# Sixteen-head cross-attention: scores with keys on the partitions, a separate maximum pass, and probabilities that are used without being turned

## The chip, the cores and the metric

The program runs on one core of one Trainium2 chip. The metric is the device time of one execution in microseconds (us). Three runs of the kernel before gave 4020.28, 4038.67 and 4040.84 us; their median, 4038.67 us, is the time before.

## The reference

Two layers follow one another, each an attention and a feed-forward block with residuals; the change lies in the first attention alone. For 8 batches of 512 queries (256 wide) and 1024 context rows (512 wide), with 16 heads of 64, one null key and one null value shared by all heads, it is

```python
scale = DH ** (-0.5)
q = _split_heads(jnp.einsum('bnd,df->bnf', x, Wq))
kv = jnp.einsum('bmc,cf->bmf', context, Wkv)
k, v = jnp.split(kv, 2, axis=-1)
k, v = (_split_heads(k), _split_heads(v))
k = jnp.concatenate((nk, k), axis=-2)        # nk, nv: the null key and value
v = jnp.concatenate((nv, v), axis=-2)
sim = jnp.einsum('bhid,bhjd->bhij', q * scale, k)
attn = jax.nn.softmax(sim, axis=-1)
out = jnp.einsum('bhij,bhjd->bhid', attn, v)
out = jnp.einsum('bnf,fd->bnd', out.transpose(0, 2, 1, 3).reshape(b, -1, INNER), Wout)
out = (out - mu) * jax.lax.rsqrt(var + EPS) * ln_scale + ln_bias
```

Its input is the layer-normed x, and its output is added to x. All is float32.

## The kernel before

`cross_attention_16` (L52) is the first of four functions that run one after the other; the others are not changed. It goes through 8 batches, and in a batch through 8 pairs of heads (`all_pairs`, L135; two pairs make a quad, which shares one load of the value weights). Every engine has its own program with the same loops, and semaphores set the order between them.

To keep float32 precision at the faster rate of the type fp32r, an operand is split into a leading part ("high") and the rest ("low"), and a product is made of three matmuls, high by high, high by low and low by high (`three`, L414). Keys (L436), queries (L448) and values (L458) are made in this way: 12 matmuls of 512 columns for each half of the keys, 6 of 512 columns for the queries of a pair, 96 of 256 columns for the values of a quad.

A pair is worked off in 8 steps (L556 to L580), one for each block of 128 queries and each of the two heads. In a step TensorE makes the scores of 128 queries on the partitions by 1024 keys (`scores`, L480: the 64 high rows and the 64 low rows of the keys are stacked on 128 partitions, so two matmuls for each 512 keys do). VectorE copies them out and takes the row maximum in one instruction (`maximum`, L713, L719). ScalarE makes the exponential with the maximum as bias and the row sum as a by-product (`exponent`, L635, L640). TensorE turns the 128x1024 probabilities in eight 128x128 transposes (`transposes`, L493, L500) into two PSUM banks, which ScalarE (L646) and VectorE (L729) copy to SBUF. When four steps have given half of the queries, TensorE multiplies with the values (`weighted_values`, L503, L516). These matmuls are 64 columns wide and put the two heads of the pair on the two halves of the PSUM partitions; those of the first half of the queries are spread over steps 4 to 7, those of the second half come behind the steps. The reciprocal denominators are spread to the turned form with four more transposes a half (`spread_norms`, L521, L529), and VectorE normalises (L785).

Keys, queries, values, scores, turned context and output take turns in two PSUM buffers of 1024 columns (`slot`, L207; the order is written out in the lists of L66 to L69). In the last pair of a batch the context and x of the next batch are turned (L420, L428), the null scores are made (L470), and the output product follows (L532, L539: 64 instructions of 256 columns on the whole array). GpSimd makes the high parts and splits the weights (L318 to L354), and finishes the layer norm of the output (L363).

Of the kernel before, what the change touches and what calls it, by code (L numbers as in the profile page):

```python
# [15 lines left out]
F32 = mybir.dt.float32  # L16
# [35 lines left out]
def cross_attention_16(nc, batches, x, ctx, Wq, Wkv, null_kv, Wout, ln_scale, ln_bias, x1):  # L52
# [3 lines left out]
    QUADS = PAIRS // 2  # L56
    STEPS = 8
    SCALE = DH ** -0.5
    LEAST = -3e38
# [4 lines left out]


    EVEN = ["S2", "K0'", "S3", "K1'", "S4", "Q'", "S5", "V0", "S6", "V1", "S7", "S0'", "S1'"]  # L66
    ODD = ["S2", "K0'", "S3", "K1'", "S4", "Q'", "S5", "S6", "S7", "S0'", "S1'"]
    LAST = ["S2", "C0", "S3", "C1", "S4", "C2", "S5", "C3", "S6", "X", "S7", "K0'", "K1'", "Q'", "OUT", "S0'", "S1'"]
    FINAL = [n for n in LAST if n[0] == "S" and n[-1] != "'"] + ["OUT"]  # L69
    TURNED = ["C0", "C1", "C2", "C3", "X"]  # L70
    HEAD = ["C0", "C1", "C2", "C3", "X", "K0'", "K1'", "Q'", "S0'", "S1'"]
    BANK0 = PAIRS * (STEPS + 2) + 1
    PER_QUAD = len(EVEN) + len(ODD)
    PER_BATCH = (QUADS - 1) * PER_QUAD + len(EVEN) + len(LAST)
    assert PER_QUAD % 2 == 0 and PER_BATCH % 2 == 0

    class At:

        def __init__(self, b, q, odd, last_quad, final):
            self.b, self.q, self.odd, self.final = b, q, odd, final
            self.last_quad, self.last = last_quad, last_quad and odd == 1
            self.more = not (self.last and final)

            self.after_batch = isinstance(q, int) and q == 0 and odd == 0 and not (isinstance(b, int) and b == 0)
            self.par = odd
            self.names = ((LAST if self.more else FINAL) if self.last else ODD) if odd else EVEN

        def even(self):  # L90
            return At(self.b, self.q, 0, self.last_quad, self.final)

        def next_quad(self):

            return (0 if self.last_quad else self.q + 1), self.b * QUADS + (self.q + 1)

        def slot(self, name):

            n = len(HEAD) + odd_offset(self.odd) + self.names.index(name)
            return n % 2, self.b * (PER_BATCH // 2) + self.q * (PER_QUAD // 2) + n // 2  # L100

        def before(self, name):

            n = len(HEAD) - len(LAST) + LAST.index(name)
            return n % 2, self.b * (PER_BATCH // 2) + n // 2

        def pair(self, plus=0):

            return self.b * PAIRS + self.q * 2 + (self.odd + plus)

        def step(self, s):

            return self.b * (PAIRS * STEPS) + self.q * (2 * STEPS) + (self.odd * STEPS + s)

        def half(self, h):

            return self.b * (PAIRS * 2) + self.q * 4 + (2 * self.odd + h)

        def bank0(self, s):


            return self.b * BANK0 + self.q * (2 * STEPS + 4) + (self.odd * (STEPS + 2) + s + 1)

        def bank0_norm(self, h):

            return self.b * BANK0 + self.q * (2 * STEPS + 4) + (self.odd * (STEPS + 2) + STEPS + 1 + h)

    def odd_offset(odd):
        return len(EVEN) if odd else 0

    def head_slot(name):
        n = HEAD.index(name)
        return n % 2, n // 2

    def all_pairs(eng, body):  # L135


        def quad(b, q, last_quad, final):
            body(At(b, q, 0, last_quad, final))
            body(At(b, q, 1, last_quad, final))  # L140

        def batch(b, final):
            quad(b, 0, False, final)
            with eng.Fori(1, QUADS - 1) as q:
                quad(b, q, False, final)
# [1938 lines left out]
```

## Time and profile before

| | |
|---|---|
| median of three runs | 4038.67 us |
| the profiled execution: span from the first to the last instruction | 4025.9 us |
| TensorE matmuls busy | 3578.4 us, 89% |
| VectorE busy | 2690.7 us, 67% |
| ScalarE busy | 1979.8 us, 49% |
| GpSimd busy | 1130.4 us, 28% |
| first attention, from the start to its last GpSimd addition | 2808.4 us |

The profile is of one execution. Its span leaves out what lies before the first and behind the last instruction; against the median of the runs that is 12.8 us. Busy time counts a matmul from its start until its result is written, so neighbours overlap in it, and what a matmul costs is read from the start of one to the start of the next. The first attention fills some 70% of the span; the page's slices 1 to 28 of 40 belong to it.

### The profile page before, as it was taken

How to read it: one execution, taken by the hardware profiler on the slowest of the kernel's cores; microseconds unless marked ns; L12 is line 12 of the kernel's file. 1: busy time of each engine (PE TensorE's matmuls, PEld its weight loads, DVE VectorE, ACT ScalarE, POOL GpSimd, SP SyncE). 2: the span in 40 equal slices, each digit the busy share in tenths (PEclk: the TensorE clock that was granted, in tenths of full speed). 3: DMA queues.
4: the chain of work that ended last, by engine and by line, in shares of the span. 5: the costliest groups of instructions: out<-in, count | busy, mean ns of one | idle time of the engine just before them, and what ended most of it. 6: DMA issues, size and time to landing. Idle time of an engine off the chain costs nothing. (4 is left out here: it accounts for less than half of the span.)

```text
span 4025.9 us, 69761 instructions
## 1 busy us (share of the span) xinstructions
PE 3578.4 (89%) x24306; PEld 2733.1 (68%) x24306; DVE 2690.7 (67%) x5148; ACT 1979.8 (49%) x3242; POOL 1130.4 (28%) x976
## 2 busy tenths in 40 slices
PE   7999999999999999999999999997454999999788
PEld 6777777777777777777777777775233666666577
DVE  5765767566566666657666666664786888888644
ACT  3444445344444434434444444443344888878422
POOL 3322322323233232323323323321012232232122
PEclk8999999999999999999999999999697999999899
DMA  2000001001000100100110010000112111111111
GB/s 77 23 29 29 18 29 35 14 23 39 29 15 29 35 23 14 43 25 14 38 34 15 14 43 24 14 24 22 62 47 84 33 53 42 57 52 37 44 42 32
DMA packets 173395, 136.79 MB, mean 34 GB/s; under 512 B 7136, under 2 KB 163168, under 8 KB 173152
## 3 DMA queue, kind: packets, MB, share of 16 engines
q1 hardware_dynamic: 173152, 133.62, 10.7%
q8 instruction: 144, 2.36, 0.2%
q14 instruction: 99, 0.81, 0.1%
HBM read 116.82 MB, written 16.78 MB: 33 GB/s over the span
## 5 line engine op out<-in xcount | busy, mean ns | idle before, releaser
L719 DVE CUSTOM_DVE_ANT_0 a_scored<-a_slot,a_zero 128x1024 f32<-128x1024 f32 x512 | 626.6, 1224 | 668.1 <-PE a_slot L489 652.3
L640 ACT ACTIVATE a_probs<-a_scored,a_bias 128x1024 f32<-128x1024 f32 x512 | 591.1, 1154 | 487.6 <-DVE a_bias L723 487.0
L500 PE MATMUL a_tb<-a_ident,a_probs 128*128 128x128 f32 x4096 | 559.9, 279 | 88.9 <-DVE a_pt L729 76.8
L500 PEld LDWEIGHTS a_tb<-a_ident,a_probs 128*128 128x128 f32 x4096 | 488.9, 144 | 182.0 <-DVE a_pt L729 88.1
L516 PE MATMUL a_pv<-a_pt,a_v 128*64 128x256 f32 x4096 | 531.1, 397 | 2.7 <-issue 2.7
L343 POOL TENSOR_SCALAR a_kst<-a_k_raw 128x1024 fp32r<-128x1024 f32 x128 | 132.2, 1051 | 1240.8 <-ACT a_k_raw L622 1240.8
L646 ACT COPY a_pt<-a_tb 128x512 f32<-128x512 f32 x512 | 298.8, 584 | 221.4 <-PE a_tb L500 219.7
L516 PEld LDWEIGHTS a_pv<-a_pt,a_v 128*64 128x64 f32 x4096 | 274.4, 139 | 162.5 <-issue 66.6
L729 DVE COPY a_pt<-a_tb 128x512 f32<-128x512 f32 x512 | 348.8, 681 | 40.3 <-PE a_tb L500 40.3
L1751 DVE CUSTOM_DVE_ANT_0 c_masked<-c_slot,c_penalty 128x1024 f32<-128x1024 f32 x256 | 312.6, 1221 | 32.1 <-PE c_slot L1590 28.0
L1669 ACT ACTIVATE c_probs<-c_masked,c_shift 128x1024 f32<-128x1024 f32 x256 | 295.1, 1153 | 46.0 <-DVE c_shift L1751 45.2
L416 PE MATMUL a_slot<-a_wvh,a_cTh 128*128 128x256 f32 x1024 | 295.3, 288 | 16.6 <-ACT a_q_raw L633 16.6
L1600 PEld LDWEIGHTS c_tb<-c_ident,c_probs 128*128 128x128 f32 x2048 | 221.5, 142 | 114.3 <-ACT c_probs L1669 53.1
L1600 PE MATMUL c_tb<-c_ident,c_probs 128*128 128x128 f32 x2048 | 283.6, 281 | 7.5 <-DVE c_pt L1758 6.7
L417 PE MATMUL a_slot<-a_wvl,a_cTh 128*128 128x256 f32 x1024 | 289.5, 283 | 0.0
L418 PE MATMUL a_slot<-a_wvh,a_cTl 128*128 128x256 f32 x1024 | 289.4, 283 | 0.0
L745 DVE TENSOR_TENSOR a_kst<-a_k_raw,a_kst 64x1024 fp32r<-64x1024 f32 x128 | 253.1, 1977 | 4.0
L1758 DVE COPY c_pt<-c_tb 128x512 f32<-128x512 f32 x256 | 176.7, 690 | 101.4 <-PE c_tb L1600 100.5
L489 PE MATMUL a_slot<-a_kst,a_qs0h 128*128 128x512 f32 x512 | 223.2, 436 | 18.2 <-issue 16.8
L489 PE MATMUL a_slot<-a_kst,a_qs1h 128*128 128x512 f32 x512 | 221.2, 432 | 10.3 <-ACT a_q_raw L633 9.4
L416 PEld LDWEIGHTS a_slot<-a_wvh,a_cTh 128*128 128x128 f32 x1024 | 195.8, 191 | 35.7 <-issue 35.7
L416 PE MATMUL a_slot<-a_cTh,a_wkh 128*128 128x512 f32 x512 | 214.5, 419 | 1.9 <-issue 1.9
(222 smaller groups left out, 7261.5 us busy)
## 6 DMA issues: line engine op xcount, KB each, us to landing
a_ctx_in<-in_ctx SPq DMA_DIRECT2D x32, 512.0 KB, 4.8
a_wk_raw<-in_L_xattn_Wkv SPq DMA_DIRECT2D x64, 256.0 KB, 2.7
a_wv_raw<-in_L_xattn_Wkv SPq DMA_DIRECT2D x32, 512.0 KB, 3.7
a_wq_raw<-in_L_xattn_Wq SPq DMA_DIRECT2D x64, 128.0 KB, 2.4
c_k_in<-in_ctx SPq DMA_DIRECT2D x16, 512.0 KB, 4.3
c_v<-in_ctx SPq DMA_DIRECT2D x16, 512.0 KB, 3.9
a_xn<-in_x SPq DMA_DIRECT2D x8, 512.0 KB, 4.3
a_xo<-in_x SPq DMA_DIRECT2D x8, 512.0 KB, 4.1
```

Of the source, the lines that this page charges most:

```text
L416: nc.tensor.matmul(out, a[0], b[0], start=start, stop=False)
L417: nc.tensor.matmul(out, a[0], b[1], start=False, stop=False)
L489: mm = nc.tensor.matmul(out[:, n * 512:(n + 1) * 512], qs[par][w][:, e, t * P:(t + 1) * P], kst[par][e][:, n * 512:(n + 1) * 512], start=( ...
L500: mm = nc.tensor.transpose(tb[k][:, j * P:(j + 1) * P], p[s % 2][:, m:m + P], ident[:, :])
L516: mm = nc.tensor.matmul(pv[h][e * DH:(e + 1) * DH, 0:HALF], v[:, k, col:col + DH], pt[h][:, e, k, :], start=(k == 0), stop=(k == MT - 1))
L640: nc.scalar.activation(p[s % 2][:, :], scored[s % 2][:, :], ACT.Exp, bias=bias[:, s:s + 1], scale=SCALE, accum_out=dsum[:, s:s + 1]).then_ ...
L646: nc.scalar.copy(pt[h][:, e, 0:4, t * P:(t + 1) * P], tb[0][:, :].rearrange("p (k q) -> p k q", k=4)).then_inc(tb_free[0], 1)
L719: nc.vector.tensor_tensor_reduce(scored[s % 2][:, :], src[:, :], zero[:, 0:1].to_broadcast([P, M]), 1.0, LEAST, ALU.add, ALU.max, rowmax[: ...
L729: nc.vector.tensor_copy(pt[h][:, e, 4:8, t * P:(t + 1) * P], tb[1][:, :].rearrange("p (k q) -> p k q", k=4)).then_inc(tb_free[1], 1)
L1600: mm = nc.tensor.transpose(tb[k][:, j * P:(j + 1) * P], p[s % 2][:, m:m + P], ident[:, :])
L1669: nc.scalar.activation(p[s % 2][:, :], masked[s % 2][:, :], ACT.Exp, bias=shift[:, s % 4:s % 4 + 1], scale=-1.0, accum_out=dsum[:, g, s // ...
L1751: nc.vector.tensor_tensor_reduce(masked[s % 2][:, :], slot[where[0]][:, :], penalty[:, :], 1.0, BIG, ALU.add, ALU.min, shift[:, s % 4:s % ...
```

## The change

The scores are made with the keys on the partitions and the queries along the free dimension, so that their exponentials already have the form in which the value product takes them. The functions `transposes`, `spread_norms`, `exponent` with its bias and its row sum, and both copies of the turned probabilities go.

- A pair has 8 blocks of 128 keys. `scores` makes a block for both heads and all 512 queries in 8 matmuls of 512 columns: three products of high and low parts, and a fourth that subtracts the maximum (`rows` holds the negative maximum of each query as a row). Each of them has 64 rows: head 0 on partitions 0 to 63, head 1 on 64 to 127, alternating, into two different PSUM banks.
- The maximum is found beforehand in a pass of its own, for the next pair: `look` makes scores of the high parts alone, queries on the partitions, 8 times two matmuls of 64 rows by 512 columns into one PSUM tile of two banks, `mx`; `maximum` reduces each to one column a head; `shifts` and `null_columns` combine them with the null scores; `turn_rows` turns the result into rows (four transposes).
- The exponential has neither bias nor row sum. GpSimd adds the 8 blocks of exponentials up (`add`, 7 additions of 128x1024 a pair), and `sums` adds over the partitions with ones on TensorE and leaves the denominators in the form in which they are needed. The null key's share comes in through one more matmul in `sums` and one in `weighted_values`.
- `weighted_values` makes a block's product for 512 queries at once, in 2 calls of 64 columns each where 4 calls of 256 columns stood.
- PSUM: two tiles of two banks for scores, one of two banks for `mx`, one bank for the value product, and one bank, `turn`, that all other fills (keys, queries, values, context, x, null scores, rows, sums, output) take one after the other. ScalarE copies the high part out of it, VectorE subtracts and writes the low part (`low`), both straight from PSUM; only then it is free.
- Context has four input buffers instead of two. The output product of a batch is made in pair 1 of the next batch. The 8 pairs of a batch stand written out, and the loop runs over batches. GpSimd keeps the splitting of weights and the layer norm's end.

New functions, cut to those that the next section speaks of; TensorE's loop over the pairs is cut behind `sums`, and what follows there is the rest of the same pieces (turned context, null scores, values, the second output half at k = 5, `queries` at k = 7):

```diff
+            def look(at, j, i):
+                n, t, par = i // QT, i % QT, j % 2
+                pe.wait_ge(hi_done, at.split(f"K{j}.{n}") + 1)
+                wait(pe, mx_free, at.pair(j) * CHUNKS + i)
+                for e in range(2):
+                    r = slice(e * DH, (e + 1) * DH)
+                    mm = nc.tensor.matmul(mx[:, e, :], qT[par][0][r, t * P:(t + 1) * P], kT[par][0][r, n * 512:(n + 1) * 512],
+                                          start=True, stop=True)
+                mm.then_inc(mx_full, 1)
...
+            def turn_rows(at, j):
+                pe.wait_ge(cols_done, at.pair(j) + 1)
+                acquire(at, f"R{j}")
+                for t in range(QT):
+                    mm = nc.tensor.transpose(turn[:, t * P:(t + 1) * P], cols[:, t, :, :].rearrange("p e d -> p (e d)"),
+                                             ident[:, :])
+                mm.then_inc(turn_full, 1)
...
+            def scores(at, j, k):
+                i, par, m = k % 2, j % 2, slice(k * P, (k + 1) * P)
+                if k == 0:
+                    pe.wait_ge(turn_free, at.place(f"R{j}") + 1)
+                wait(pe, exp_done, at.block(j, k) - 1)
+                for n, (a, b) in enumerate(((kT[par][0], qT[par][0]), (kT[par][0], qT[par][1]), (kT[par][1], qT[par][0]),
+                                            (None, rows[par]))):
                     for e in range(2):
+                        r = slice(e * DH, (e + 1) * DH)
+                        left = shift_rows[r, :] if a is None else a[r, m]
+                        mm = nc.tensor.matmul(st[i][:, e, :], left, b[r, :], start=(n == 0), stop=(n == 3))
+                mm.then_inc(st_full, 1)
...
+            def weighted_values(at, j, k):
+                par = j % 2
+                pe.wait_ge(exp_done, at.block(j, k) + 1)
+                if k == 0:
+                    quad = j // 2
+                    pe.wait_ge(turn_free, at.place(f"V{quad}.3") + 1)
+                    wait(pe, pvs_done, at.pair(j))
+                    nc.tensor.matmul(pv[:, :], v0_rows[:, :], rows[par][:, :], start=True, stop=False, skip_group_check=True)
+                for e in range(2):
+                    col = par * P + e * DH
+                    mm = nc.tensor.matmul(pv[e * DH:(e + 1) * DH, :], v[(j // 2) % 2][:, k, col:col + DH], p[:, k % RING, e, :],
+                                          start=False, stop=(k == BLOCKS - 1), skip_group_check=True)
+                mm.then_inc(pv_done, 1)
...
+            def sums(at, j):
+                par = j % 2
+                pe.wait_ge(sum_done, at.pair(j) * ADDS + ADDS)
+                acquire(at, f"D{j}")
+                nc.tensor.matmul(turn[:, :], sum_rows[:, :], rows[par][:, :], start=True, stop=False, skip_group_check=True)
+                for e in range(2):
+                    mm = nc.tensor.matmul(turn[e * DH:(e + 1) * DH, :], ones[:, :], total[par][:, e, :],
+                                          start=False, stop=True, skip_group_check=True)
+                mm.then_inc(turn_full, 1)
...
+                for j in range(PAIRS):
+                    follows = j < 7 or at.more
+                    nxt = j + 1
+                    quad, i = j // 2 + 1, 2 * (j % 2)
+                    for k in range(BLOCKS):
+                        if k < BLOCKS - 1:
+                            scores(at, j, k + 1)
+                        elif follows:
+                            scores(at, nxt, 0)
+                        if follows:
+                            if k == 0:
+                                if j == 7:
+                                    pe.wait_ge(turn_free, at.place("C7+") + 1)
+                                keys(at, nxt, 0)
+                            if k == 1:
+                                look(at, nxt, 0)
+                                keys(at, nxt, 1)
+                            if k in (2, 3, 4):
+                                look(at, nxt, 2 * k - 2)
+                        if j == 6 and at.more:
+                            if k == 2:
+                                turn_x(at, "X0+", at.b + 1)
+                            if k in (3, 4, 5):
+                                turn_context(at, f"C{2 * k - 6}+", at.b + 1)
+                            if k == 7:
+                                turn_context(at, "C7+", at.b + 1)
+                        elif j == 7 and at.more:
+                            if k in (3, 4, 5):
+                                values(at, 4, k - 3)
+                        elif j < 6:
+                            if k == 3:
+                                values(at, quad, i)
+                            if k == 4 and j == 1 and at.before:
+                                output(at, "O0", at.b - 1)
+                            if k == 5:
+                                values(at, quad, i + 1)
+                        if k == 6 and follows:
+                            turn_rows(at, nxt)
+                        weighted_values(at, j, k)
+                        if follows:
+                            if k == 1:
+                                look(at, nxt, 1)
+                            if k in (2, 3, 4):
+                                look(at, nxt, 2 * k - 1)
+                        if k == 1 and (j or at.before):
+                            sums(at, j - 1)
...
+            def add(at, j, k):
+                par = j % 2
+                pool.wait_ge(exp_done, at.block(j, k) + 1)
+                if k == 1:
+                    if j == 0 and at.before:
+                        pool.wait_ge(turn_full, at.place("K1.0"))
+                    elif j >= 2 or at.before:
+                        pool.wait_ge(turn_full, at.place(f"D{j - 2}") + 1)
+                    before = p[:, 0, :, :]
+                else:
+                    pool.wait_ge(sum_done, at.pair(j) * ADDS + (k - 1))
+                    before = total[par][:, :, :]
+                nc.gpsimd.tensor_tensor(total[par][:, :, :], before, p[:, k % RING, :, :], ALU.add).then_inc(sum_done, 1)
...
+            def exponent(at, j, k):
+                act.wait_ge(st_full, at.block(j, k) + 1)
+                wait(act, pv_done, at.block(j, k) - (RING - 1))
+                back = k - RING
+                if back >= 0:
+                    act.wait_ge(sum_done, at.pair(j) * ADDS + max(back, 1))
+                elif not (isinstance(at.b, int) and at.b == 0 and j == 0):
+                    act.wait_ge(sum_done, at.pair(j - 1) * ADDS + (back + BLOCKS))
+                nc.scalar.activation(p[:, k % RING, :, :], st[k % 2][:, :, :], ACT.Exp, scale=SCALE).then_inc(exp_done, 1)
...
+            def store_sums(at, j):
+                filled(at, f"D{j}")
+                wait(act, rden_done, at.pair(j))
+                nc.scalar.copy(den[:, :], turn[:, :]).then_inc(turn_free, 1)
...
+            def store_pv(at, j):
+                act.wait_ge(pv_done, at.block(j, BLOCKS - 1) + 1)
+                wait(act, norm_done, at.pair(j) - 1)
+                nc.scalar.copy(pvs[j % 2][:, :], pv[:, :]).then_inc(pvs_done, 1)
...
+            def low(at, name, dst, src, hi):
+                dve.wait_ge(hi_done, at.split(name) + 1)
+                nc.vector.tensor_tensor(dst, src, hi.bitcast(F32), ALU.subtract).then_inc(turn_free, 1)
...
+            def maximum(at, j, i):
+                dve.wait_ge(mx_full, at.pair(j) * CHUNKS + (i + 1))
+                nc.vector.tensor_reduce(most[:, i // QT, i % QT, :], mx[:, :, :], AX_X, ALU.max).then_inc(mx_free, 1)
...
+            def normalise(at, j):
+                n = at.pair(j)
+                dve.wait_ge(turn_free, at.place(f"D{j}") + 1)
+                wait(dve, norm_done, n)
+                nc.vector.reciprocal(rden[:, :], den[:, :]).then_inc(rden_done, 1)
+                dve.wait_ge(rden_done, n + 1)
+                dve.wait_ge(pvs_done, n + 1)
+                nc.vector.tensor_tensor(oT[:, j % PAIRS, :], pvs[j % 2][:, :], rden[:, :], ALU.mult).then_inc(norm_done, 1)
```

## Rows read from the trace of the kernel before

**Rows 1.** The page: busy time by engine, and the granted clock by slices.
```profile
PE 3578.4 (89%) x24306; PEld 2733.1 (68%) x24306; DVE 2690.7 (67%) x5148; ACT 1979.8 (49%) x3242; POOL 1130.4 (28%) x976
...
PEclk8999999999999999999999999999697999999899
```
**Rows 2.** Stretches of one batch each: start:end, length, busy us and (instructions) by engine.
```profile
369.90:716.00 346.10, 327.70 (x2097) 257.86 (x2097) 225.22 (x441) 158.03 (x270) 104.08 (x83) 0.97 0.09 27
716.00:1063.00 347.00, 326.23 (x2099) 256.94 (x2098) 225.95 (x441) 157.92 (x270) 104.90 (x83) 0.98 0.08 27
```
**Rows 3.** Whom TensorE waited for in the first of these stretches: total us, times, longest.
```profile
PE a_tb L500 <- DVE a_pt L729: 9.5, 4, 3.0
PE a_slot L416 <- ACT a_q_raw L633: 2.2, 4, 0.6
```
**Rows 4.** TensorE in order of time inside a pair: start us, us, engine, line, operation.
```profile
1007.89 0.28 PE L417 MATMUL a_slot<-a_wvl,a_cTh 128*128 128x256 f32 x1
1008.01 0.28 PE L418 MATMUL a_slot<-a_wvh,a_cTl 128*128 128x256 f32 x1
...
1011.37 0.39 PE L489 MATMUL a_slot<-a_kst,a_qs1l 128*128 128x512 f32 x1
1011.60 0.40 PE L489 MATMUL a_slot<-a_kst,a_qs1h 128*128 128x512 f32 x1
...
1012.07 1.04 PE L500 MATMUL a_tb<-a_ident,a_probs 128*128 128x128 f32 x8
1013.04 1.08 PE L516 MATMUL a_pv<-a_pt,a_v 128*64 128x256 f32 x8
1014.05 0.50 PE L489 MATMUL a_slot<-a_kst,a_qs1h 128*128 128x512 f32 x1
1014.39 0.40 PE L489 MATMUL a_slot<-a_kst,a_qs1l 128*128 128x512 f32 x1
```
**Rows 5.** The same view in a step without a value product.
```profile
1436.63 1.03 PE L500 MATMUL a_tb<-a_ident,a_probs 128*128 128x128 f32 x8
1437.42 0.49 PE L416 MATMUL a_slot<-a_cTh,a_wkh 128*128 128x512 f32 x1
```
**Rows 6.** The same view: weight loads of TensorE, and the last output product.
```profile
1022.83 0.19 PEld L489 LDWEIGHTS a_slot<-a_kst,a_qs1l 128*128 128x128 f32 x1
...
1023.20 0.88 PEld L500 LDWEIGHTS a_tb<-a_ident,a_probs 128*128 128x128 f32 x8 [0.18 <-ACT a_rb L657]
...
2781.43 14.05 PE L539 MATMUL a_slot<-a_wout,a_oT 128*128 128x256 f32 x64 [1.82 <-DVE a_oT L795]
```
**Rows 7.** VectorE, groups by line: xcount | busy us, mean ns of one.
```profile
L1234 DVE TENSOR_REDUCE b_hmax<-b_h 128x1 f32<-128x1024 f32 x32 | 39.0, 1220 | 1.1
L790 DVE TENSOR_TENSOR a_tmp<-a_pv,a_rb 128x256 f32<-128x256 f32 x128 | 54.3, 424 | 173.5 <-ACT a_rb L657 173.5
L829 DVE TENSOR_TENSOR a_cTl<-a_k_raw,a_cTh 128x1024 fp32r<-128x1024 f32 x16 | 19.5, 1220 | 3.3 <-POOL a_cTh L354 3.3
L774 DVE RECIPROCAL a_rden<-a_den 128x4 f32<-128x4 f32 x128 | 22.8, 178 | 4.4
L1766 DVE RECIPROCAL c_rden<-c_dsum 128x8 f32<-128x8 f32 x32 | 6.2, 193 | 0.0
```
**Rows 8.** One VectorE line with two SBUF inputs: minimum, median and maximum ns.
```profile
L745 DVE TENSOR_TENSOR a_kst<-a_k_raw,a_kst x128: 1211/1515/3254, 37.5 to 2736.8; 64x1024 fp32r<-64x1024 f32 x128
```
**Rows 9.** ScalarE, copies out of PSUM, groups by line.
```profile
L646 ACT COPY a_pt<-a_tb 128x512 f32<-128x512 f32 x512 | 298.8, 584 | 221.4 <-PE a_tb L500 219.7
...
L687 ACT COPY a_v<-a_slot 128x1024 f32<-128x1024 f32 x64 | 65.0, 1016 | 283.7 <-PE a_slot L418 283.7
```
**Rows 10.** GpSimd, additions of 128x1024, groups by line.
```profile
L369 POOL TENSOR_TENSOR a_xn<-a_xn,a_lnw 128x1024 f32<-128x1024 f32 x8 | 20.8, 2598 | 0.6
L373 POOL TENSOR_TENSOR a_xo<-a_xn,a_xo 128x1024 f32<-128x1024 f32 x8 | 18.9, 2368 | 1.2 <-POOL a_xn L369 1.0
```
**Rows 11.** In order of time: the first scores, and the last addition of this part.
```profile
42.99 0.76 PE L489 MATMUL a_slot<-a_kst,a_qs0h 128*128 128x512 f32 x1 [3.92 <-issue]
...
2806.09 2.34 POOL L373 TENSOR_TENSOR a_xo<-a_xn,a_xo 128x1024 f32<-128x1024 f32 x1
```

More of the change, by code:

```diff
@@ L128, in odd_offset @@
[L128 to L145, printed above, removed]
[L146 to L147 removed]
+    OPEN = [f"C{i}" for i in range(8)] + ["X0", "X1", "Q0", "K0.0", "K0.1", "N0", "V0.0", "V0.1", "V0.2", "R0", "V0.3", "Q1"]
@@ new lines, in cross_attention_16, with __init__, place, count @@
+    class At:
+        def __init__(self, b, first, last):
+            self.b, self.first, self.last = b, first, last
+            self.before, self.more = not first, not last
+            self.names = OPEN + FIRST if first else MIDDLE if not last else LAST + END
+        def place(self, name, kinds=ALL):
+            def count(names):
+                return sum(f[0] in kinds for f in names)
+            if self.first:
+                return count(self.names[:self.names.index(name)])
+            if name in self.names:
+                b, n = self.b, count(self.names[:self.names.index(name)])
+            else:
+                b, n = self.b - 1, count(MIDDLE[:MIDDLE.index(of_next(name))])
+            return b * count(MIDDLE) + (count(OPEN) + count(FIRST) - count(MIDDLE) + n)
+        def split(self, name):
+            return self.place(name, SPLIT)
+        def pair(self, j):
+            return self.b * PAIRS + j
+        def block(self, j, k):
+            return self.b * (PAIRS * BLOCKS) + (j * BLOCKS + k)
@@ L460, in values, with queries @@
+            def queries(at, j):
+                pe.wait_ge(wq_split, at.pair(j) * 2 + 2)
+                acquire(at, f"Q{j}")
+                for c in range(DC):
+                    mm = three(turn[:, :], [w[:, c, :] for w in wq], [t[:, c, :] for t in xT], c == 0, c == DC - 1)
+                mm.then_inc(turn_full, 1)
+            def values(at, quad, i):
                 if i == 0:
-                    pe.wait_ge(wv_split, quad * 2 + 2)
-                out = acquire(where)
-                for t in range(4):
-                    m = (4 * i + t) * P
+                    pe.wait_ge(wv_split, (at.b * 4 + quad) * 2 + 2)
+                acquire(at, f"V{quad}.{i}")
+                for t in range(2):
+                    m = (2 * i + t) * P
@@ L532, in output @@
-            def output(at):
-                where = at.slot("OUT")
-                out = acquire(where)
-                pe.wait_ge(norm_done, at.half(2))
-                for t in range(QT):
+                mm.then_inc(turn_full, 1)
+            def look(at, j, i):
[7 more added lines that the diff above has]
+                mm.then_inc(mx_full, 1)
```

1013 lines of the change are left out of this document (469 added, 544 removed).

## The prediction, made before the changed kernel ran

> **What bounds the kernel now.** I read the page's busy shares first, then the stretch of one batch, then whom TensorE waits for, then TensorE in order of time. TensorE is the busiest engine at 89% [rows 1], and inside the first attention it stands higher: one batch takes 346 to 347 us, of which it is busy 326 to 328, VectorE 225, ScalarE 158, GpSimd 104, at a granted clock of 0.97 to 0.98 [rows 2]. So a batch is about as long as TensorE's own list, plus pauses that are mostly too short to show as idle time: its longest wait in a batch is 9.5 us, on VectorE's copy of turned probabilities [rows 3]. The reader should see that only a shorter TensorE list, or fewer pauses in it, can shorten a batch; 1 us a batch is 8 us of the program.
>
> **Prices on TensorE**, from start to start. A 512-column fp32r matmul takes 0.23 us (1011.37 to 1011.60), a 256-column one 0.12 (1007.89 to 1008.01) [rows 4]. Eight transposes take 0.79 us when a whole-array matmul follows [rows 5]. A float32 instruction of 256 columns on the whole array takes 14.05/64 = 0.22 us [rows 6]. The value product's eight instructions of that length take 1.01 us (1013.04 to 1014.05) [rows 4], not 1.76: the two 64-column halves run side by side, four slots of 0.22, and 0.13 is left over. Going there and back costs more: the eight transposes ahead of it take 0.97 instead of 0.79, and the first scores behind it 0.34 instead of 0.23. That is 0.18 + 0.13 + 0.11 = 0.42 us for a visit to the split array, 0.2 for each change of form. The Trainium skill (TensorEngine Tiling (Array Packing), Key Properties) says that a change of tiling mode, other than of the tile, drains TensorE. The trace agrees with these 0.2 us; by the rule every change between whole array, two row halves and two column halves pays, without it only those at the column halves.
>
> **The list before, per pair** (per batch times 8): scores 32 x 0.23 = 7.4; transposes 8 x 0.79 = 6.3; value product 64 instructions, two at a time, 32 x 0.22 = 7.0; keys 24 x 0.23 = 5.5; queries 6 x 0.23 = 1.4; values 48 x 0.12 = 5.8; eight transposes for the norms 0.8: 34.2, or 273 a batch. With the output 64 x 0.22 = 14, forty transposes of context and x 4 and the null scores 3 it is 294. Five visits a pair at 0.42 are 17. The remaining 347 - 294 - 17 = 36 us are waits.
>
> **The list after.** Removed a pair: the transposes, 6.3, and the norms', 0.8. Added: looks 8 x 0.23 = 1.8; rows, four transposes, 0.4; sums 0.23 + two float32 slots of 512 columns at 0.44 = 1.1; the null value's matmul 0.2. The value product keeps its columns (16 calls of 512 for 32 of 256). Scores are 64 matmuls of 64 rows. If the two heads' row halves run side by side as the column halves do, they are 32 slots and stay at 7.4, and a look is one slot. This is the one price that no row shows; it lies between 0.23 and 0.46 us for two matmuls. I take 0.23, because the nearest rows, the column halves, overlap fully, and two weight loads fit into a slot: one is 0.19 us long, but eight come in 0.88, one every 0.11 [rows 6]. The Trainium skill (TensorE: Matmul & The Clock Gate, Part 3) says that matmuls in different row groups run concurrently, starting some 4 ns apart; no row here shows it, and by it the sum is this one. So a pair is 30.6 us, a batch 245 + 21 = 266.
>
> Changes of form: along the eight blocks of an ordinary pair I count 25 (scores and looks in rows, keys, values, queries, rows and the first of sums whole, products in columns; six of them in block 1). At 0.2 they are 5 us a pair, 40 a batch, for 17 before. Bounds 0.1 and 0.3: 20 and 60 a batch.
>
> Waits after: `mx` has one buffer, so from one look to the next pass its result, 0.39 us behind its start [rows 4], a reduction of 1.22 [rows 7] and two hand-overs of some 0.05: 1.7 us. TensorE does 1.5 between looks 2 and 3 and between 6 and 7 (one product with its visit), and 1.2 between 3 and 4 and between 5 and 6 (one block of scores): 2 x 0.2 + 2 x 0.5 = 1.4 us a pair. `turn` has one buffer too: after queries, ScalarE's copy of 0.58 [rows 9] and VectorE's subtraction, 0.7 for 512 columns (0.42 for 256, 1.04 ns for each more) [rows 7], with 0.3 around them make 1.6, while only scores, 1.1, stand ahead of the next keys: 0.4; rows to scores 0.2. So 2.0 a pair, 16 a batch, and 4 for pairs 6 and 7, where turned context and values crowd into `turn`: 20. Bounds: 10, and the 36 of before.
>
> Together 266 + 40 + 20 = 326 us a batch against 347: -21, or -168 in eight.
>
> **What lies beside.** ScalarE: 8 exponentials out of PSUM at the 1.02 of an equal copy [rows 9] and 8 copies of 0.58 are 13 us of a pair's 41; each exponential has a whole block of TensorE's work, over 3 us, ahead of its use. VectorE: 8 x 1.22, about four subtractions of 0.7, the product 0.7 and a reciprocal of 512 columns, 0.7 at one element in 1.04 ns or 2.1 by the slope from four to eight columns, 15 ns [rows 7]: under 18 a pair, and nothing waits for the reciprocal within the pair. GpSimd: 7 additions of 2.37 to 2.60 [rows 10], 17 to 18, beside at most the 13 that it has now (104/8): 31 of 41. It may fall behind by three blocks, as four buffers hold exponentials, and `sums` asks for its last addition about two blocks later. DMAs move by whole blocks and stay early.
>
> **Head and tail.** The first scores started at 42.99 us [rows 11]. With all fills through one bank (ten turned pieces of 0.44 + 0.58 + 0.7 us, keys and queries one by one, eight looks of 1.7, rows, values) I reach about 75. Twelve of these 32 are value matmuls that the batch's sum has already; 20 remain. At the end the last denominators stand ahead of the output: copy, reciprocal, product, some 5. So +25.
>
> -168 + 25 = -143: the span of 4025.9 becomes 3883, and 4038.67 becomes about 3895 us.
>
> **Rivals.**
> - The row halves don't overlap, so the change does not do what it counts on: 256 + 64 slots of a batch double, +320 x 0.23 = 74 us, less the 16 of waits that they cover: 384 a batch, +37 x 8 + 25 = +321, 4360 us. It decides from 143/(8 x 320) = 0.06 more for a slot, that is from 0.29 us. For it: no row has 64-row matmuls. Against: the column halves.
> - A change of form costs 0.4, because both sides of it refill: +40 a batch, 366, +19 x 8 + 25 = +177, 4215 us. For it: the whole visit costs 0.42 and I can only halve it by guess; it decides from 0.29 a change.
> - GpSimd becomes the bound: 31 + 7 x 2.0 = 45 us a pair, 360 a batch, 4170 us. For it: a VectorE instruction with two SBUF inputs takes between 1.21 and 3.25 us [rows 8]. Against: of VectorE's large instructions only the normalising product will have two SBUF inputs. The Trainium skill (SBUF — State Buffer, Summary: rules for kernel authors) says that GpSimd and VectorE with two SBUF inputs block each other wholly; the spread of these rows agrees, and this rival is what it would do at every addition.
> - More is gained: changes at row halves are free (nine visits to the columns, 3.8 us a pair, 30 a batch) and waits shrink to 8: 304, -43 x 8 + 25 = -319, 3720 us.
>
> **How the numbers follow.** Chances: forecast 0.64, no overlap 0.15, dear changes 0.07, GpSimd 0.03, more gained 0.11. The forecast's own range, with changes at 0.1 to 0.3 and waits at 10 to 36, is 3750 to 4010. The range of 3690 to 4240 leaves out the first rival and the end of the last. About 0.5%, 20 us, can be told from no change. Faster by more: nine tenths of the forecast and all of the last, 0.69; within it 0.04; slower 0.27.
>
> **What would show it.** The two heads' score matmuls start within some 10 ns, and pairs of them follow at 0.23 us (at 0.46 the first rival is right). A batch of 326 us; eight reductions a pair of 1.2 us with TensorE waiting for them at four looks; additions on GpSimd of 2.4 to 2.6 us and no wait of TensorE for them; 0.2 us lost at each change of form. The forecast is wrong if a batch takes over 340 or under 310 us.

## The result, and the profile after

The changed kernel takes 4011.49 us (median of 20 runs, 4000.44 to 4021.12), the kernel before 4022.88 us beside it (20 runs, among them the three whose median of 4038.67 the prediction starts from): a ratio of 0.9967 with a 95% interval of 0.9957 to 0.9977. It is 11 us faster, not the 143 forecast, and that is within the 0.5% that the prediction calls no change.

On the page of the kernel after (busy us, share of the span), TensorE is busy 79 us less than before, and GpSimd has become a busy engine, 43% for 28% [rows 1]:

```profile
span 4012.2 us, 59136 instructions
PE 3499.2 (87%) x21362; PEld 2186.5 (54%) x21362; DVE 2214.1 (55%) x3145; ACT 1589.8 (40%) x2266; POOL 1732.7 (43%) x1139
```

The stretches of one middle batch, pair by pair in the order 7, 0, 1, 2, 3, 4, 5, 6 (length, busy us of each engine, granted clock, DMA), stand against the batch of [rows 2]:

```profile
709.10:759.00 49.90, 47.82 (x274) 31.23 (x272) 18.24 (x20) 13.96 (x19) 17.89 (x12) 0.93 0.04 10
759.00:796.60 37.60, 35.84 (x202) 20.69 (x200) 17.98 (x19) 12.79 (x17) 24.70 (x14) 1.00 0.08 25
796.60:849.60 53.00, 50.08 (x266) 32.75 (x264) 20.54 (x28) 13.96 (x19) 20.11 (x12) 1.00 0.03 8
849.60:887.30 37.70, 35.91 (x202) 20.75 (x200) 19.30 (x23) 12.79 (x17) 23.56 (x14) 1.00 0.08 25
887.30:932.10 44.80, 37.79 (x202) 21.62 (x200) 25.85 (x19) 13.00 (x17) 26.34 (x15) 0.92 0.26 87
...
1007.40:1050.20 42.80, 37.82 (x194) 19.68 (x192) 28.74 (x33) 17.16 (x25) 23.01 (x14) 0.96 0.07 22
sum 341.10, PE 316.98 PEld 188.19 DVE 168.43 ACT 109.22 POOL 179.24; mean PE 39.62 PEld 23.52 DVE 21.05 ACT 13.65 POOL 22.40
```

The four ordinary pairs take 37.6 to 37.7 us, which is the forecast of 30.6 + 5.0 + 2.0. The batch is 341 us, not 326, and over the 340 that the prediction names as its sign of being wrong. Pair 3 has the same 202 matmuls as pair 2 and takes 7.1 us more: TensorE is idle 7.0 us in it instead of 1.8, and busy 1.9 us longer at a clock of 0.92. VectorE is the odd one: 25.85 us busy with the same 19 instructions as in pair 0 (17.98). TensorE's waits (us, times, longest) name the place:

```profile
PE a_mx L468 <- DVE a_most L783: 92.9, 215, 1.6
PE a_turn L476 <- DVE a_cols L802: 44.6, 16, 5.4
```

The first row is the 1.4 us a pair forecast for the looks (90 in 64 pairs). The second was not in the sum. In order of time, VectorE's chain of shifts in pair 3, and GpSimd beside it:

```profile
910.31 0.54 DVE L788 TENSOR_TENSOR a_top<-a_most 128x8 f32<-128x8 f32 x1
910.88 2.33 DVE L790 TENSOR_TENSOR a_shift<-a_top,a_null_all 128x8 fp32r<-128x8 f32 x1
913.24 2.30 DVE L792 TENSOR_TENSOR a_z<-a_null_all,a_shift 128x8 f32<-128x8 f32 x1
915.46 2.38 DVE L793 TENSOR_SCALAR a_cols<-a_shift 128x8 f32<-128x8 f32 x1
917.76 2.38 DVE L799 CAST a_cols<-a_p 128x16 fp32r<-128x16 f32 x1
920.18 0.17 DVE L802 TENSOR_TENSOR a_cols<-a_p,a_cols 128x8 f32<-128x8 f32 x1
```
```profile
908.43 2.40 POOL L322 TENSOR_TENSOR a_total<-a_total,a_p 128x1024 f32<-128x1024 f32 x1
910.78 2.40 POOL L336 TENSOR_TENSOR a_xn<-a_xn,a_lnw 128x1024 f32<-128x1024 f32 x1
913.14 2.37 POOL L322 TENSOR_TENSOR a_total<-a_total,a_p 128x1024 f32<-128x1024 f32 x1
915.48 2.33 POOL L341 TENSOR_TENSOR a_xo<-a_xn,a_xo 128x1024 f32<-128x1024 f32 x1
917.77 2.33 POOL L322 TENSOR_TENSOR a_total<-a_total,a_p 128x1024 f32<-128x1024 f32 x1
```

Instructions of 8 and 16 columns take VectorE 2.3 us here, and each ends within 0.04 us of the end of a GpSimd instruction. Between the additions (L322) stand the steps that finish x1 (L336, L341), so GpSimd leaves no gap. In pair 6 the four instructions that normalise x show the same:

```profile
1008.79 5.52 DVE L831 TENSOR_SCALAR a_xn<-a_xn,a_mvx,a_rstdx 128x256 f32<-128x256 f32 x4
```

The theory: GpSimd's additions hold up VectorE's instructions on SBUF, the wait of TensorE behind them also costs clock, and that is most of the missing 15 us a batch. The rival: those pairs are long for other reasons (more work on GpSimd, the one bank for fills, slow small instructions).

### The profile page after: what moved, and what is told of

It reads as the page before. It is cut to its first block and busy times, and to the rows that moved or that the text cites. A ratio compares the mean times of both kernels' runs of the same rounds, so it can differ in the third digit from the quotient of the medians.

```text
span 4012.2 us, 59136 instructions
## 1 busy us (share of the span) xinstructions
PE 3499.2 (87%) x21362; PEld 2186.5 (54%) x21362; DVE 2214.1 (55%) x3145; ACT 1589.8 (40%) x2266; POOL 1732.7 (43%) x1139
## 5 line engine op out<-in xcount | busy, mean ns | idle before, releaser
L322 POOL TENSOR_TENSOR a_total<-a_total,a_p 128x1024 f32<-128x1024 f32 x384 | 913.4, 2379 | 877.6 <-ACT a_p L657 876.7
L783 DVE TENSOR_REDUCE a_most<-a_mx 128x2 f32<-128x1024 f32 x512 | 627.0, 1225 | 601.0 <-PE a_mx L468 590.6
L657 ACT ACTIVATE a_p<-a_st 128x1024 f32<-128x1024 f32 x512 | 524.5, 1025 | 753.3 <-PE a_st L490 741.3
L503 PE MATMUL a_pv<-a_p,a_v 128*64 128x512 f32 x2048 | 564.4, 630 | 0.1
L322 POOL TENSOR_TENSOR a_total<-a_p 128x1024 f32<-128x1024 f32 x64 | 152.8, 2387 | 373.4 <-ACT a_p L657 373.4
L403 PE MATMUL a_turn<-a_wvh,a_cTh 128*128 128x256 f32 x1024 | 304.0, 297 | 1.2 <-ACT a_pair_rows L665 0.7
L404 PE MATMUL a_turn<-a_wvl,a_cTh 128*128 128x256 f32 x1024 | 290.7, 284 | 0.0
L405 PE MATMUL a_turn<-a_wvh,a_cTl 128*128 128x256 f32 x1024 | 290.1, 283 | 0.0
L403 PE MATMUL a_turn<-a_cTh,a_wkh 128*128 128x512 f32 x512 | 216.4, 423 | 30.5 <-DVE a_qT1l L756 18.2
L808 DVE RECIPROCAL a_rden<-a_den 128x512 f32<-128x512 f32 x64 | 214.4, 3350 | 20.3 <-ACT a_den L670 20.2
L490 PE MATMUL a_st<-a_pair_rows,a_shift_rows 64*128 64x512 f32 x1024 | 208.3, 398 | 0.0
```

The costliest lines, as they stand in the source:

```text
L322: nc.gpsimd.tensor_tensor(total[par][:, :, :], before, p[:, k % RING, :, :], ALU.add).then_inc(sum_done, 1)
L403: nc.tensor.matmul(out, a[0], b[0], start=start, stop=False)
L404: nc.tensor.matmul(out, a[0], b[1], start=False, stop=False)
L405: return nc.tensor.matmul(out, a[1], b[0], start=False, stop=stop)
L490: mm = nc.tensor.matmul(st[i][:, e, :], left, b[r, :], start=(n == 0), stop=(n == 3))
L503: mm = nc.tensor.matmul(pv[e * DH:(e + 1) * DH, :], v[(j // 2) % 2][:, k, col:col + DH], p[:, k % RING, e, :], start=False, stop=(k == BLO ...
```

## The experiments

**x1's steps apart.** Of the changed kernel, the three steps of x1 go to other places in pair 3.

```diff
+                    if j == 3 and at.before:
+                        finish_x1(at.b - 1, 0)
                     add(at, j, 2)
+                    if j == 3 and at.before:
+                        finish_x1(at.b - 1, 1)
...
-                        if j == 3 and at.before and k in (4, 5, 6):
-                            finish_x1(at.b - 1, k - 4)
+                        if j == 3 and at.before and k == 7:
+                            finish_x1(at.b - 1, 2)
```

> Theory (GpSimd's instruction in flight holds up VectorE's small instructions): with the three steps that finish x1 placed in pair 3 after additions 1, 2 and 7 instead of 4, 5 and 6, the five small instructions of the maximum chain in pair 3 fall from 2.3 us each to some 0.17 to 0.6, TensorE's 5.4 us wait for a_cols goes, and pair 3 falls from 44.8 to about 38 us in seven batches: -49 us, 3962. Rival (the pair is long because GpSimd has three more instructions of 2.4 us in it, wherever they stand): the pair stays near 44 us and the time within 10 us of 4011.

Measured: 3966.28 us, ratio 0.9863 (0.984 to 0.9886). Pair 3 in this kernel, and one instruction of the chain, with one of x's for contrast (xcount | busy us, mean ns):

```profile
880.90:918.50 37.60, 35.83 (x201) 20.74 (x200) 17.99 (x19) 12.79 (x17) 27.02 (x15) 1.00 0.04 15
```
```profile
L835 DVE TENSOR_SCALAR a_xn<-a_xn,a_mvx,a_rstdx 128x256 f32<-128x256 f32 x32 | 40.3, 1320 | 1.2 <-POOL a_rstdx L326 1.2
...
L794 DVE TENSOR_TENSOR a_shift<-a_top,a_null_all 128x8 fp32r<-128x8 f32 x64 | 10.7, 167 | 2.2
```

GpSimd is as busy in the pair as before (27.02 us for 26.34), but the chain finds it idle: the mean of this instruction (L790 of the changed kernel) falls from 403 to 167 ns, TensorE's wait for `a_cols` is no longer among its larger ones, and the clock is 1.00. The rival that the amount of work counts falls.

**Short additions.** `add` covers two columns of each head in blocks 2 to 7.

```diff
+                n = S if k == 1 else 2
-                nc.gpsimd.tensor_tensor(total[par][:, :, :], before, p[:, k % RING, :, :], ALU.add).then_inc(sum_done, 1)
+                nc.gpsimd.tensor_tensor(total[par][:, :, 0:n], before[:, :, 0:n], p[:, k % RING, :, 0:n], ALU.add
+                                        ).then_inc(sum_done, 1)
```

> This kernel leaves out most of the denominators' additions: additions 2 to 7 of a pair go over 2 columns of a head instead of 512. Theory (blocking): the instructions that GpSimd keeps in pair 3, the three steps of x1, stand apart, so the chain is held up at most once or twice there, pair 3 falls to 38 to 40 us, and normalising x in pair 6 falls from 5.5 us to under 3: together some -45 us, range -30 to -65. The other pairs stay at 37.6. Rival (small instructions of VectorE are slow there for a reason of their own, or the shared time goes to memory traffic): under 10 us change.

Measured: 3926.57 us, ratio 0.9766 (0.975 to 0.9782), more than expected. Pairs 1, 3, 6 and 7 of a middle batch:

```profile
780.10:831.60 51.50, 50.05 (x266) 32.72 (x264) 18.82 (x28) 13.97 (x19) 6.62 (x12) 1.00 0.03 9
869.20:906.90 37.70, 35.92 (x202) 20.73 (x200) 16.85 (x19) 12.80 (x17) 13.69 (x15) 1.00 0.22 71
982.20:1021.90 39.70, 36.19 (x194) 19.11 (x192) 26.72 (x33) 17.16 (x25) 10.07 (x14) 1.00 0.08 24
1021.90:1070.20 48.30, 46.23 (x273) 29.78 (x272) 17.08 (x20) 13.97 (x19) 4.89 (x12) 0.96 0.03 10
```

With the ordinary pairs still at 37.6 to 37.7, a batch is 328 us against the forecast 326. So 13 of the 15 us that a batch lacked go when the additions are short. Of these, 7.1 in pair 3 and 3.1 in pair 6 go by way of VectorE, and so do 1.5 in pair 1. In the changed kernel a single instruction of four columns is held up there, and the queries' low part on VectorE comes late behind it (TensorE's wait for it is 1.8 us, with short additions 0.3, where the instruction takes 0.17):

```profile
839.96 2.08 DVE L821 TENSOR_SCALAR a_mvy<-a_mvy 128x4 f32<-128x4 f32 x1 [0.19 <-DVE a_mvy L819]
839.64 2.37 POOL L322 TENSOR_TENSOR a_total<-a_total,a_p 128x1024 f32<-128x1024 f32 x1 [9.91 <-ACT a_p L657]
```

The rest is in pair 7, where TensorE's idle time stays at 2.1 us and the clock is 0.96 instead of 0.93; by which way the additions would reach that is not shown. This kernel also moves less through SBUF. That this is not the cause is seen from the kernels before and behind it in this list: with all additions in full, pair 3 falls to the same 37.6 us and pair 6 to the same 39.7.

**x normalised earlier.** In VectorE's blocks, with GpSimd's root moved to block 3 of pair 5:

```diff
-                        if at.more and j == 5 and k == 6:
+                        if at.more and j == 5 and k == 0:
                             x_statistics(at.b + 1)
-                        if at.more and j == 6 and k == 0:
+                        if at.more and j == 5 and k == 6:
                             normalise_x(at.b + 1)
```

> The statistics of the next x go from pair 5 block 6 to pair 5 block 0, the root behind GpSimd's addition 3 of pair 5, and the four normalising instructions from pair 6 block 0 to pair 5 block 6, where nothing on VectorE follows within a block. Theory: the wait of 1.4 us ahead of look 1 of pair 6 and what it shifts go: pair 6 from 42.8 to about 41 us, -10 to -15 us in seven batches, about 4000. Rival: the turned context pieces of pair 6 are held by VectorE's reciprocal and by the one bank anyway, the saving is given back there, and pair 6 stays within 0.3 us.

Measured: 3993.98 us, ratio 0.9934 (0.9917 to 0.995), about 13 us less than the changed kernel by the two ratios, as expected. Pair 6 takes 39.7 us, as with short additions, at a clock of 1.00 instead of 0.96. One normalising instruction takes 406 ns instead of 1320:

```profile
L831 DVE TENSOR_SCALAR a_xn<-a_xn,a_mvx,a_rstdx 128x256 f32<-128x256 f32 x32 | 11.1, 406 | 1.2 <-POOL a_rstdx L326 1.2
```

The work was not removed, it was placed where GpSimd is idle, and the rival falls.

**Additions on VectorE.** `add` moves unchanged to VectorE, at the end of each block.

```diff
-                nc.gpsimd.tensor_tensor(total[par][:, :, :], before, p[:, k % RING, :, :], ALU.add).then_inc(sum_done, 1)
+                nc.vector.tensor_tensor(total[par][:, :, :], before, p[:, k % RING, :, :], ALU.add).then_inc(sum_done, 1)
```

> The seven additions of a pair go from GpSimd to VectorE, each at the end of VectorE's block, nothing else. Theory (what the batch lost is VectorE held up by GpSimd's additions): an addition costs VectorE about 1.2 us (the nearest row is its other 128x1024 instruction, 1.22), 8.5 us a pair on 21 of 37.6, and pairs 3 and 6 fall to the 38 and 40 us that they had with short additions: 3930 to 3955, ratio 0.977 to 0.983. Rival (VectorE, now in order behind the exponentials, makes the low parts of keys and queries and the maxima late): every pair grows by 1 us or more, 4000 or above.

Measured: 4047.96 us, ratio 1.0057 (1.0043 to 1.0072): a miss of the theory. An addition costs the expected 1.25 us:

```profile
L799 DVE TENSOR_TENSOR a_total<-a_total,a_p 128x1024 f32<-128x1024 f32 x384 | 481.1, 1253 | 10.4 <-ACT a_p L640 7.3
```

In one step the theory holds: the chain is free of GpSimd here too (its instructions take 166 to 177 ns), pair 3 falls from 44.8 to 38.4 us, and TensorE's waits for `a_cols` from 44.6 us in all to 8.6. But pair 6 stays at 42.5 to 44.7 in the middle batches, every ordinary pair grows to 38.5, and the pairs where VectorE also has the layer norms' work grow more (pair 2 to 41.3, pair 5 to 42.1). In order behind the additions, low parts and maxima come late: TensorE waits 71 us in all for the queries' low parts instead of 29, and 109 for the maxima instead of 93. GpSimd is the better place for the additions, if the chain is kept clear of them.

**Order of the scores.** What lets the two row halves run side by side: the alternation of the heads in the program, or not?

```diff
-                for n, (a, b) in enumerate(((kT[par][0], qT[par][0]), (kT[par][0], qT[par][1]), (kT[par][1], qT[par][0]),
-                                            (None, rows[par]))):
-                    for e in range(2):
+                for e in range(2):
+                    for n, (a, b) in enumerate(((kT[par][0], qT[par][0]), (kT[par][0], qT[par][1]),
+                                                (kT[par][1], qT[par][0]), (None, rows[par]))):
```

> The eight score matmuls of a block go head by head (four of one row half, then four of the other) instead of alternately. Theory (two row halves run side by side only when their matmuls alternate): a block's scores take seven slots of 0.23 us instead of four, +0.69 us x 512 blocks = +353 us, about 4365, which also prices what the change owes to the overlap. Rival (TensorE, or what sits ahead of it, overlaps them in any order): within 20 us of 4011.

Measured: 4021.58 us, ratio 0.9999 (0.999 to 1.0009): the theory fell, the rival held. An ordinary pair takes 37.85 us instead of 37.65. TensorE in order of time, a block's scores in the changed kernel, and in this one:

```profile
710.40 0.50 PE L490 MATMUL a_st<-a_qT1h,a_kT1h 64*128 64x512 f32 x2
710.74 0.40 PE L490 MATMUL a_st<-a_qT1l,a_kT1h 64*128 64x512 f32 x2
710.97 0.41 PE L490 MATMUL a_st<-a_qT1h,a_kT1l 64*128 64x512 f32 x2
711.20 0.42 PE L490 MATMUL a_st<-a_pair_rows,a_shift_rows 64*128 64x512 f32 x2
```
```profile
733.32 0.50 PE L490 MATMUL a_st<-a_qT1h,a_kT1h 64*128 64x512 f32 x2
733.55 0.51 PE L490 MATMUL a_st<-a_qT1l,a_kT1h 64*128 64x512 f32 x2
733.78 0.51 PE L490 MATMUL a_st<-a_qT1h,a_kT1l 64*128 64x512 f32 x2
734.01 0.52 PE L490 MATMUL a_st<-a_pair_rows,a_shift_rows 64*128 64x512 f32 x2
```

Both show four slots of 0.23 us (the first of the changed kernel is 0.34, behind a change of form), although in the second kernel's program the other head's first matmul stands behind four of this head. The Trainium skill (TensorE: Matmul & The Clock Gate, Part 3: Packing small matmuls — row/col tiling) has matmuls start strictly in program order; by that a block would take three slots more, +353 us in all. The measurement, +13 by the two ratios, decides against it here.

**One row half.** What the overlap itself is worth:

```diff
-                        r = slice(e * DH, (e + 1) * DH)
+                        r = slice(0, DH)
```

> The second head's score matmuls are fed from the first head's 64 rows too, so that both heads sit in one row half (it leaves the second head's scores out); number, shape and order of the instructions stay. Theory (what the change owes to the row halves is that two of them run at once): a block's scores take eight slots of 0.23 us instead of four, +0.92 us x 512 blocks = +470, about 4480; with the clock and the waits unchanged that is the price of the first rival of the prediction. Rival (64-row matmuls go at 0.115 us each whichever rows they take): within 20 us of 4011.

Measured: 4345.59 us, ratio 1.0816 (1.0783 to 1.085). The gain of two halves is real; an ordinary pair without it:

```profile
847.70:890.90 43.20, 42.49 (x202) 26.59 (x200) 18.99 (x19) 12.78 (x17) 23.70 (x14) 1.00 0.07 22
```

The run misses the 4480 of the theory: an ordinary pair grows by 5.6 us, not 7.4. Of the 1.8 us between them, 1.1 are TensorE's idle time, which falls from 1.8 to 0.7; the rest was not traced. That the time is within 15 us of the prediction's first rival, 4360, is partly luck: that rival also doubled the looks, and it started from a batch of 326 us. The trace bears on the order of the scores too:

```profile
708.44 0.62 PE L490 MATMUL a_st<-a_qT1h,a_kT1l 64*128 64x512 f32 x2
708.68 0.50 PE L468 MATMUL a_mx<-a_kT0h,a_qT0h 64*128 64x512 f32 x1
708.90 0.62 PE L490 MATMUL a_st<-a_pair_rows,a_shift_rows 64*128 64x512 f32 x2
```

All eight scores of the block, here in one row half, stand ahead of the look in the program; one matmul of the look starts ahead of the last of them.

**Null scores later.** On TensorE and VectorE alike:

```diff
-                            if k == 1:
+                            if k == 2:
                                 null_scores(at, "N+")
```

> The 24 matmuls of the null key's scores move in pair 7 from block 1, behind the denominators' sums, to block 2, behind the value product. Theory (waits also cost clock): TensorE's wait of 0.7 us for ScalarE's copy of the denominators goes, and with it the stretch of 5 us at a granted clock of 0.50 to 0.52 behind it; the clock of pair 7 rises from 0.93 towards 1.00 and the pair falls from 49.9 to 47 to 48.5 us, -10 to -20 us in seven batches. Rival (the null scores' own 32-column matmuls bring the clock down wherever they stand): pair 7 stays at 49 to 50 and the clock falls one block later.

Measured: 4006.85 us, ratio 0.9957 (0.9943 to 0.9971), not told apart from the changed kernel. Pair 7 is 47.7 to 52.3 us long over the middle batches and its clock 0.90 to 0.96. In the batch from 710 us, TensorE's wait for the denominators is gone, and still the granted clock falls to 0.70 and 0.50 in the two slices of 2 us right behind the null scores (24 matmuls, of 16 columns each in the trace, 721.9 to 724.5 us). In the changed kernel it falls to 0.50, the lower of its two levels, in the course of the null scores, one block earlier. The rival is the better account: the clock falls with these short matmuls at both places where they stood. It does not have to: with x normalised earlier, pair 7 of one batch keeps 1.00 and takes 47.2 us.

**The head.** The null key's weights are made between the last turned x and the first keys; queries of pair 1 and the last values go ahead of the rows:

```diff
-                if i in (1, 3, 5):
+                if i % 2:
                     values(first, 0, i // 2)
+            queries(first, 1)
...
             turn_rows(first, 0)
-            values(first, 0, 3)
-            queries(first, 1)
```

> Only the head ahead of the first scores is reordered: the null key's weights are made on VectorE while GpSimd is idle, ahead of the first queries' and keys' low parts, and the first rows are turned behind the last values and the queries of pair 1. Theory (the head's 48.7 us over the kernel before are waits of TensorE on these two): the 9.6 us ahead of the null scores fall to some 1.5 and the 5.8 ahead of the rows to under 1; first scores at 77 to 80 us instead of 91.7, -12 to -14 us in all. Rival (the one bank for all fills sets the head, whatever the order): under -5 us.

Measured: 4008.1 us, ratio 0.9959 (0.9945 to 0.9973), not told apart from the changed kernel. In the trace the first scores start at 85.0 us instead of 91.7, not at 77 to 80: the wait for the null key's weights (6.4 us) goes and the one ahead of the rows falls from 3.8 to 1.5, but the clock stays low. The head of this kernel, from 50 to 92 us, in three stretches:

```profile
50.00:60.00 10.00, 7.95 (x42) 6.64 (x41) 3.20 (x4) 0.59 (x1) 0.29 (x1) 0.66 0.14 41
60.00:85.00 25.00, 18.30 (x92) 15.78 (x93) 9.66 (x18) 3.04 (x6) 0.00 (x0) 0.80 0.00 0
85.00:92.00 7.00, 7.00 (x31) 5.27 (x33) 0.00 (x0) 2.40 (x3) 2.52 (x2) 0.76 0.01 2
```

In the changed kernel the same stretches have 0.54, 0.84 and 0.76. Whether its pauses hold the clock down, and which, was not tried.

**Edits together.** The kernel with x1's steps, x's normalising, the null scores and the head as above:

> All four edits together: x1's steps apart (as measured, some -50), x normalised in pair 5 (some -25), null scores in block 2 of pair 7 and the reordered head. Theory (they are separate places, so they add up): -50 - 25 - 15 - 13 = some -100 against the changed kernel, about 3910, ratio to the kernel before 0.972 to 0.976. Rival (x1's steps and x's normalising are held up by the same additions, and what is freed at one place is given back at the other): 3930 to 3950.

Measured: 3931.55 us, ratio 0.9772 (0.9756 to 0.9787), faster than both kernels: 2.3% against the kernel before. The time misses the theory (about 3910) and lies in the rival's range, but the rival's mechanism is not what the pairs show: pair 3 takes 37.6 and pair 6 39.7 us, all of what the two edits gave alone. What falls short are the other two: the first scores start at 85.3 us, 6.4 earlier where 13 were expected, and pair 7 takes 47.8 to 49.6 us in the middle batches instead of 49.7 to 50.3, some 9 us in all where 15 were. By the two ratios the four edits gave 78 us.

**A reciprocal in two.**

```diff
-                            normalise(at, j - 1)
+                            if j == 6 and at.more:
+                                first_half(at, j - 1)
+                            else:
+                                normalise(at, j - 1)
```

> The kernel of the four edits with the null scores back in block 1, and in pair 6 the reciprocal of the denominators cut in two: columns 0 to 255 in block 5, the rest with the product at the end of block 7. Theory (the 3.35 us reciprocal delays the low part of turned context C6, so that TensorE waits 1.5 us ahead of C7 in pair 6): the pair falls from 39.7 to 37.5 to 38.5, -8 to -15 us in seven batches, less some 4 for the null scores: 3918 to 3928, ratio 0.974 to 0.976. Rival (the piece ahead is late through the copy and the one bank, not the reciprocal): pair 6 stays at 39.7 and the time at 3930 to 3940.

Measured: 3936.73 us, ratio 0.9777 (0.9761 to 0.9793), the same as the kernel of four edits. Pair 6 falls from 39.7 to 38.8 us, less than was expected, so the reciprocal does hold up the pair in part; pair 7, with the null scores back in block 1, is 48.0 to 50.2 us. Nothing of it is left in the time.

## Why the prediction was wrong

- **TensorE's list: right.** An ordinary pair takes the forecast 37.6 us, and the waits at the looks are 1.45 us a pair for 1.4. The row halves side by side were the one price that no row of before showed; it was taken over from the column halves, and the one-half kernel bears it out. A change of form costs the 0.2 us assumed. In pair 0 the last matmul in row halves lasts 0.32 us until the next start and the first on the whole array 0.34, where 0.23 is the price of each:

```profile
761.34 0.39 PE L468 MATMUL a_mx<-a_kT1h,a_qT1h 64*128 64x512 f32 x2
761.66 0.50 PE L403 MATMUL a_turn<-a_cTh,a_wkh 128*128 128x512 f32 x1
762.00 0.40 PE L404 MATMUL a_turn<-a_cTl,a_wkh 128*128 128x512 f32 x1
762.24 0.39 PE L405 MATMUL a_turn<-a_cTh,a_wkl 128*128 128x512 f32 x1
```

- **What lies beside: wrong, the step that failed.** The sum has no term for VectorE held up by GpSimd. VectorE was put at "under 18 us a pair", which holds in two of the four ordinary pairs, and the GpSimd rival at 0.03 because "of VectorE's large instructions only the normalising product will have two SBUF inputs". The small ones were left out, and they stand on the path: rows are turned only after the whole chain. Rows 8 held the price, a spread of 1.21 to 3.25 us for an instruction with two SBUF inputs; the small ones pay it as well. The Trainium skill (SBUF — State Buffer, Summary: rules for kernel authors) says that of the two the later one waits until the first is done, for two SBUF inputs and for VectorE's two-port modes; the trace agrees, as the chain's instructions end with GpSimd's. The rival had the blocking right and who pays for it wrong: the additions keep their 2.38 us and no pair is bound by GpSimd (17.9 to 26.3 us busy in pairs of 37.6 to 53.0), but VectorE waits, and where GpSimd leaves no gap an eight-column instruction costs 2.3 us.
- **One pair walked, the others added up.** Pairs 1, 6 and 7 got the extra work of their fills on TensorE, pair 3 nothing, and nobody's place on VectorE and GpSimd was looked at. Three steps of x1 in the blocks of the chain, and x's normalising in the block of the first looks, were there to be seen in the code.
- **The clock.** The sum has no term for it. Pair 3 loses 5.2 us as idle time and another 1.9 at a clock of 0.92; both go when the chain is free. Pair 7's 0.93 and the head's 0.54 to 0.84 belong to the changed kernel; no edit here brought the head to 1.00, and pair 7 lies between 0.90 and 1.00 over the batches of the other runs. What decides that stays open.
- **The head.** First scores were forecast at about 75 us and start at 91.66, 48.7 later than before. Of this 17 us miss, the reordered head gave back 6.7.
- **The reciprocal** was put at 0.7 to 2.1 us and takes 3.35.
- **The range.** The prediction's own range for the forecast, 3750 to 4010, does not come out of its bounds: changes at 20 to 60 us and waits at 10 to 36 make a batch of 296 to 362, that is 3656 to 4184. The result fell where the prediction had put 0.04, within 0.5% of no change.

That so little changed is a near cancellation. From the first scores to the last addition of this part, the kernel before takes 2765.4 us [rows 11] and the changed one 2707.9, by these two rows of it:

```profile
91.66 0.50 PE L490 MATMUL a_st<-a_qT0h,a_kT0h 64*128 64x512 f32 x2
2797.26 2.34 POOL L341 TENSOR_TENSOR a_xo<-a_xn,a_xo 128x1024 f32<-128x1024 f32 x1
```

So the batches gained 57.5 us, and the head took 48.7 of them (the other 5 us between the two spans lie behind this part). The forecast has 175 for the batches (168, and the 12 of value matmuls in the head, less the 5 at the end): 117 of what the gain fell short lie there, some 15 in each batch, and 17 in the head.

## What to carry to other kernels

Before work is given to GpSimd, list what VectorE does on SBUF beside it, small instructions first, and follow who waits for them: here a chain of six was held up five times, four of them for a whole GpSimd instruction, where GpSimd ran without gaps. Moving a few instructions to where the other engine is idle can be worth more than a shorter list: two such moves gave some 42 and 13 us by their ratios, the whole change 13. Walk every kind of pair through all engines, not one kind.

## What the runs showed of the hardware

Matmuls of the two row halves overlapped when four of one half stood ahead of the other half in the program, and cost nearly as little (4021.58 against 4011.49 us, where in one half they cost 4345.59). A RECIPROCAL of 128x512 takes 3.35 us, 6.5 ns a column, whether GpSimd works beside it or not: 58 of the 64 in the changed kernel overlap a GpSimd instruction and take 3.34 to 3.35, as the 64 do with the additions gone from GpSimd. VectorE's TENSOR_REDUCE out of PSUM stayed at 1.225 us whatever GpSimd did. Held up were TENSOR_TENSOR with two inputs in SBUF, and a TENSOR_SCALAR and a CAST with a single one. The normalising product, 128x512 with two inputs in SBUF, takes 0.69 us alone and 1.15 to 1.86 in the 41 of 64 cases where GpSimd works beside it.
